# TensorE's order in the second attention: scores and maxima of two heads in a row, then the full-array products

## The diff under test

TensorE's steps from -6 on go in pairs: scores and maxima of `s`, then of `s + 1`, then the full-array products of both steps. `LEAD_SHIFT` goes from 8 to 6 and `LAG_PV` from 5 to 7, on all engines, and both halves of `values` are issued together. The pairs begin at even steps.

```diff
-        LEAD_MAX, LEAD_SHIFT, LAG_PV, LAG_Y, LAG_YT, LAG_FINISH = 14, 8, 5, 8, 10, 11
+        LEAD_MAX, LEAD_SHIFT, LAG_PV, LAG_Y, LAG_YT, LAG_FINISH = 14, 6, 7, 8, 10, 11
...
-                def step(b, s):
+                def scores_and_maxima(b, s):
                     for half in range(2):
                         if there(b, s):
                             score(s, half)
                         if there(b, s + LEAD_MAX):
                             maximum(s + LEAD_MAX, half)
+
+                def step(b, s):
+                    scores_and_maxima(b, s)
+                    full_products(b, s)
+
+                def pair(b, s):
+                    scores_and_maxima(b, s)
+                    scores_and_maxima(b, s + 1)
+                    full_products(b, s)
+                    full_products(b, s + 1)
+
+                def full_products(b, s):
                     if (s + LEAD_SHIFT) % 4 == 0 and there(b, s + LEAD_SHIFT):
                         shift(b, s + LEAD_SHIFT)
-                    for k in range(QT):
-                        u = s - LAG_PV - 2 * k
-                        if u % 4 == 0 and there(b, u):
+                    u = s - LAG_PV
+                    if u % 4 == 0 and there(b, u):
+                        for k in range(QT):
                             values(b, u, k)
                     if (s - LAG_YT) % 4 == 0 and there(b, s - LAG_YT):
                         back(b, s - LAG_YT)
...
-                for s in range(AFTER_TAIL, U + LAG_Z3 + 1):
-                    step(0, s)
+                for s in range(AFTER_TAIL, U + LAG_Z3 + 1, 2):
+                    pair(0, s)
```

## The program it belongs to

```python
x = x + _L1_xattn_ref(_layernorm(x), ctx_768, q_w, q_b, k_w, k_b, v_w, v_b, ln_g, ln_b, tln_g, tln_b)
# in it, H = 16 heads of dh = 8, after q, k and v have been projected:
att = jnp.einsum('bthd,bnhd->btnh', q, k) / np.float32(np.sqrt(dh))
w = jax.nn.softmax(att, axis=2)
y = jnp.einsum('btnh,bnhd->bthd', w, v).reshape(B, T, D)
```

## Baseline

| | before |
|---|---|
| median of 3 runs | 569.98 us (569.88 to 570.48) |
| profiled execution's own time; its span | 571.64 us; 570.1 us |
| TensorE matmuls busy, share of the span | 502.7 us, 88% |
| VectorE busy | 484.8 us, 85% |
| ScalarE busy | 395.3 us, 69% |
| 480 to 510 us: TensorE, VectorE, ScalarE busy; granted clock | 30.00, 29.31, 25.95 us of 30; 1.00 |
| mean of one exponential; of one copy of the outputs (450 to 510 us) | 599 ns; 378 ns |

### Its profile

The page is one execution under the profiler, slowest core; times in us unless marked ns, Lnnn a source line. Parts: engine busy times, 40 slices in busy tenths (PEclk is TensorE's granted clock), DMA queues, the critical chain, the costliest instruction groups (busy, mean ns, idle before and its releaser), DMA issues. The chain is left out here.

```text
span 570.1 us, 15572 instructions
## 1 busy us (share of the span) xinstructions
PE 502.7 (88%) x5610; PEld 321.9 (56%) x5610; DVE 484.8 (85%) x1166; ACT 395.3 (69%) x852; POOL 319.6 (56%) x384
## 2 busy tenths in 40 slices
PE   2796999999999999798894999999979999999623
PEld 2342788888888888787782455555533333333303
DVE  1996799999999998867986899998878999997687
ACT  3691799999999998446452555555537888887843
POOL 1541588888888886646660787888753111113121
PEclk9895899999999999999996999999967999999776
DMA  9100000000012211000004400000000000000001
GB/s 219 44 0 1 2 10 4 8 4 13 7 41 74 71 25 44 3 1 2 1 2 57 53 1 16 18 19 18 17 8 12 14 6 2 3 3 2 1 1 74
DMA packets 13695, 12.84 MB, mean 23 GB/s; under 512 B 5099, under 2 KB 11254, under 8 KB 13398
## 3 DMA queue, kind: packets, MB, share of 16 engines
q1 hardware_dynamic: 13622, 11.88, 9.1%
HBM read 7.55 MB, written 1.05 MB: 15 GB/s over the span
## 5 line engine op out<-in xcount | busy, mean ns | idle before, releaser
L493 POOL TENSOR_TENSOR p_lo<-p,p_hi 128x512 f16<-128x512 f32 x123 | 142.2, 1157 | 42.7 <-ACT p L465 37.9
L1497 ACT ACTIVATE arena_v<-wide 128x512 f32<-128x512 f32 x128 | 76.3, 599 | 16.6 <-PE wide L1317 13.6
L1690 DVE TENSOR_REDUCE neg_max<-wide 128x2 f32<-128x512 f32 x128 | 84.1, 683 | 3.4 <-PE wide L1297 1.9
L463 ACT ACTIVATE p_hi<-wide 128x512 f16<-128x512 f32 x128 | 76.6, 599 | 11.3 <-PE wide L408 7.2
L507 DVE TENSOR_REDUCE neg_max<-wide 128x4 f16<-128x1024 f32 x64 | 78.3, 1224 | 5.7 <-PE wide L386 1.4
L1451 ACT ACTIVATE arena_v<-wide 128x256 f32<-128x256 f32 x128 | 49.1, 384 | 46.0 <-PE wide L1229 26.8
L465 ACT ACTIVATE p<-wide 128x512 f32<-128x512 f32 x128 | 77.2, 603 | 0.0
L1622 DVE SCALAR_TENSOR_TENSOR arena_o<-arena_v,gate,wide 128x256 f32<-128x256 f32 x128 | 58.5, 476 | 12.8 <-ACT arena_v L1451 10.5
L427 PE MATMUL wide<-arena_v,p_hi 128*128 128x65 f16 x512 | 54.4, 195 | 1.6 <-POOL p_lo L493 1.6
L431 PE MATMUL wide<-arena_v,p_lo 128*128 128x65 f16 x512 | 54.3, 194 | 0.0
L429 PE MATMUL wide<-arena_v,p_hi 128*128 128x64 f16 x512 | 54.2, 193 | 0.0
(11 more groups left out here) (314 smaller groups left out, 1362.9 us busy)
## 6 DMA issues: line engine op xcount, KB each, us to landing
shift_rows<-neg_max_t SPq DMA_DIRECT2D x128, 0.5 KB
arena_v<-in_f_w SPq DMA_DIRECT2D x8, 256.0 KB, 2.9
arena_o<-ctx_halves SPq DMA_DIRECT2D x12, 128.0 KB
arena_v<-arena_o SPq DMA_DIRECT2D x96, 16.0 KB
xres<-in_x SPq DMA_DIRECT2D x1, 1024.0 KB, 8.7
out<-xres SPq DMA_DIRECT2D x4, 256.0 KB, 2.2
arena_o<-in_ctx_t SPq DMA_DIRECT2D x1, 768.0 KB, 5.9
arena_v<-in_ctx_tok SPq DMA_DIRECT2D x4, 192.0 KB, 2.5
```

Of the source, the lines that this page charges most:

```text
L463: nc.scalar.activation(p_hi[:, s % RING, cols], score_bank[s % 2][:, cols], ACT.Exp, scale=SCALE0)
L493: nc.gpsimd.tensor_tensor(p_lo[:, s % RING, cols], p32[:, s % 2, cols], p_hi[:, s % RING, cols], ALU.subtract).then_inc(lo_ready, 1)
L1497: nc.scalar.activation(p1[:, s % RING1, :], score_bank[s % 2][:, :], ACT.Exp, scale=SCALE1).then_inc(p1_ready, 1)
L1690: nc.vector.tensor_reduce(neg_max1[:, g, QT * j:QT * j + QT], max_home(s)[:, :].rearrange("p (q k) -> p q k", q=QT), AX.X, ALU.max, negate ...
```

## Expected

It took a VectorE loop, with ScalarE's about as long, to set 3.5 to 3.7 us a group against 3.01: 15 to 21 us more over about 30 groups, less 1 to 2 at the end, giving 587 us (576 to 600).

## On the chip

The kernel now needs 3.9% more time.

The changed kernel took 593.12 us (median of 4, 592.74 to 593.42) against 570.23 us before (median of 4): a ratio of 1.0393 (95% interval 1.0376 to 1.0410), 22.9 us slower. The profiled span went from 570.1 to 591.6 us, by 21.5 us.

The account below looks back on a forecast made before the run.

Parts of the forecast that it names:

- The loop's size: Second attention: VectorE's wait cycle per group of four heads, with hand-overs, foretold at 3.5 to 3.7 us instead of 3.01.
- two loops: Second attention: wait cycles through VectorE and through ScalarE, each closing once a group, foretold at about the same length.
- ScalarE's loop: Per group: two exponentials, the copy of the outputs and TensorE's full-array block of about 1.5 us; about 3.5 to 3.7 us.
- VectorE's loop: Per group: last reduction, second head's scores and maxima, shift, four reductions and division; 3.5 to 3.7 us with hand-overs.
- The sum: Second attention: 0.5 to 0.7 us more in each of about 30 groups, 15 to 21 us in all.
- the last groups: End of the second attention: groups without maxima, foretold to give 1 to 2 us back.
- The saved switches: TensorE, second attention: fewer switches between half-array and full-array products, its work falling from 3.01 to roughly 2.5 us a group.
- TensorE's own sum: TensorE's work for one group of four heads in the second attention, foretold to fall from 3.01 to roughly 2.5 us.

## Review

### Why the prediction was right, and where it was off

- **The direction and the main cause were right.** The prediction said slower, 587 us (576 to 600); measured were 593.1 us. The main cause is that all the full-array products of four heads (shift, outputs' transposes, both halves of the values) fall into one block of 1.42 us behind every second pair of heads, while the readers of scores and maxima (ScalarE and VectorE), with two banks each, have only two heads to work on: with the pairs kept, but the products spread over both pairs again, the kernel took 575.8 us, so the gathering is 17.3 of the 22.9 us. In the long stretch of 25 groups that spreading takes back 13.2 of 16.8 us. With the gathering and no pairs the kernel took 581.4 us, with pairs and no gathering 575.8; the two costs, 11.5 and 6.1 us, add up to 17.6, and the remaining 5 us appear only when both are there.
- **The loop's size was right for most groups.** Foretold were 3.5 to 3.7 us a group of four heads instead of 3.01; the trace shows 3.61, with 0.76 us of idle time on VectorE in front of the first reduction of each group.
- **That two loops are equally long was right.** Moving ScalarE's copy of the outputs out from between two exponentials left the time at 592.6 us, although it shortened the groups that have no maxima from 3.53 to 3.25 us. So ScalarE's loop was 3.53 us, just below VectorE's 3.61. Shortening both, by moving the shift back as well, left groups with maxima at 3.44 to 3.56 us and the kernel at 585.6: ScalarE's loop then held 0.24 us of maxima that came behind their scores, which was not foreseen.
- **The weight put on the shift was too large.** The prediction told VectorE's loop as one through the shift (the transpose of the maxima), which VectorE can't work ahead of. With the shift back in the other pair the kernel still took 588.3 us: 4.8 us of the 22.9 came back, and in the long stretch of the profile only 2.5 of 16.8. VectorE then waited up to 0.6 us for the first maxima behind the block instead. Moving the shift left a block of 1.37 us in place of 1.42, and groups of 3.54 us in place of 3.61.
- **Mis-sized: the groups with statistics.** The sum took one length for all groups. One in four also holds the statistics, 0.40 us of VectorE, and these groups went from 3.15 to 4.00 us. Averaged over the 25 groups of the long stretch the excess is 16.8 / 25 = 0.67 us, near the upper end of the 0.5 to 0.7 foretold. The sum counted about 30 such groups where 25 carry the excess; the five too many, 3.4 us at this rate, made up by luck for part of the two terms that follow.
- **Wrong: the last groups.** They were to give 1 to 2 us back, having no maxima; the last six took 2.8 us more (14.3 to 17.1). ScalarE's loop needs no maxima, and the prediction, which had it at the full length, left it out there.
- **Not foreseen: the start.** VectorE's first division comes 1.9 us later (439.1 us instead of 437.2). With the shift alone put back it came at 435.5. VectorE's first groups, before any outputs are divided, took 3.75 us with the change, 1.07 of them waiting for the shift, and 2.87 with the shift put back (2.86 in the kernel before). So at the start it is the loop through the shift that costs the time.
- **The saved switches.** TensorE's own sum, added up from its pieces in the trace, did fall from 3.01 to 2.50 us a group, as foretold, and all of what was saved and more went into waiting. The Trainium skill's page "TensorEngine Tiling (Array Packing)", section Key Properties, says that changing the tiling mode drains TensorE. The traces agree that a switch costs: scores and maxima of two heads in a row take 0.54 us, where those of one head between full-array products take 0.32.

No run gave scores or maxima a third bank. That two banks are too few for such a block is read from the waits and from the runs that shorten or move it; it was not tried directly. Why the pairs with spread products stay 6.1 us above the kernel before is settled in part only: moving ScalarE's copy as well left 574.1 us.

### What to carry to other kernels

Before gathering one engine's work into a longer block, compare the block with what its readers can hold: here two heads, at about 0.6 us of reading each, did not cover 1.42 us of block and the scores on either side of it. Write down the loop (block, first product behind it, the reads, the product that frees the block again) for every reader, and take the longest: shortening the shorter of two nearly equal loops gives nothing, as the moved copy showed (592.6 against 593.1 us). An engine that sets the pace by its sum stops setting it when its sum falls, and what was hidden then sets it: 2.50 us of TensorE's work took 3.61 us.

### What was not expected of the hardware

- Two series of matmuls on opposite halves of the array's rows ran beside each other only while neither waited. When the maxima of a head had to wait for VectorE behind that head's scores, the eight matmuls of a pair took 0.81 us instead of 0.54. This 0.27 us a group is more than the 0.22 that pairing saved in TensorE's time otherwise: with pairs, spread products and the later copy a group took 3.06 us, against 3.01 in the kernel without pairs.
- What a full-array product costs hung on what was in front of it. The outputs' transposes take 0.37 us behind scores and 0.22 us behind the shift; the two halves of the values take 1.00 us together and 0.57 each when apart.
